# Layer 0 attention: P times V of a group in one burst of eight key blocks in place of two of four

## The edit

Both parts of `pv0` are called behind the second unit of the next group, in place of one behind the second and one behind the fourth. `move` and `joined` follow behind the start of the third unit of that group, in place of the first unit of the group after it; after the loop only the last group is left to move and join.

```diff
--- before.py
+++ after.py
@@ -563,8 +563,9 @@
                     if u + 2 < UNITS:
                         scores0(b, u + 2)
                     transposes(b * T_BATCH + u, att(b, u), u)
-                    if u >= GRP and u % 2 == 1:
-                        pv0(b, u // GRP - 1, u % GRP // 2)
+                    if u >= GRP and u % GRP == 1:
+                        pv0(b, u // GRP - 1, 0)
+                        pv0(b, u // GRP - 1, 1)
                     if fill_of(u) is not None:
                         fill(b, u)
                 pv0(b, GROUPS0 - 1, 0)
@@ -735,12 +736,11 @@
                 for u in range(UNITS):
                     if u > 0 and fill_of(u - 1) is not None and fill_of(u - 1)[0] != "o":
                         fill_hi(b, u - 1)
-                    if u >= 2 * GRP and u % GRP == 0:
-                        move(b, u // GRP - 2)
+                    if u >= GRP and u % GRP == 2:
+                        move(b, u // GRP - 1)
                     p_out(tn + u, u, u // GRP % 2)
                     if u + 2 < UNITS:
                         exp(u + 2, m + u + 2, att(b, u + 2), tn + u + 1)
-                move(b, GROUPS0 - 2)
                 move(b, GROUPS0 - 1)
 
                 act.wait_ge(rb_free, b * R_BATCH + (GROUPS0 + 2))
@@ -980,8 +980,8 @@
                 for u in range(UNITS):
                     if u + 2 < UNITS:
                         row_max(att(b, u + 2), m + u + 2, u + 2)
-                    if u >= 2 * GRP and u % GRP == 0:
-                        joined(b, u // GRP - 2)
+                    if u >= GRP and u % GRP == 2:
+                        joined(b, u // GRP - 1)
                     if u > 0 and fill_of(u - 1) is not None:
                         if u == BLK + 9:
                             dve.wait_ge(y_set, b * KT + KT)
@@ -990,7 +990,6 @@
                         g = u // GRP
                         inverse(att(b, u), u, b * (16 * R_BATCH) + 16 * (g - 1) if g >= 2 else None)
                     p_out(b * T_BATCH + u, u, u // GRP % 2)
-                joined(b, GROUPS0 - 2)
                 joined(b, GROUPS0 - 1)
                 w, cols = own[1], slice(HALF, 2 * HALF)
                 k, n = pv_bank(b, GROUPS0 - 1)
```

## The program it belongs to

```python
def _L0_conv_ref(x, gamma, beta, w_qkv, b_qkv, w_proj, b_proj):   # 8 heads of 64 channels, N = 1024
    x_norm = group_norm(x, gamma, beta)                           # 32 groups
    qkv = jnp.einsum('bchw,oc->bohw', x_norm, w_qkv) + b_qkv[None, :, None, None]
    q, k, v = jnp.split(qkv, 3, axis=1)                           # each (8, 8 heads, 64, 1024)
    attn = jnp.einsum('bhcn,bhcm->bhnm', q, k) * hd ** (-0.5)
    attn = jax.nn.softmax(attn, axis=-1)
    out = jnp.einsum('bhnm,bhcm->bhcn', attn, v)
    proj = jnp.einsum('bchw,oc->bohw', out, w_proj) + b_proj[None, :, None, None]
    return x + proj
# layer 1: the same scheme on the result, with one head of 512 channels
```

## Where the time went without the edit

| what | value |
|---|---|
| median of 3 runs | 3809.29 us |
| profiled execution, its own time | 3809.54 us |
| span of the profile | 3807.7 us |
| granted TensorE clock, mean | 0.968 |
| TensorE matmuls busy | 3469.1 us, 91% |
| VectorE busy | 1971.0 us, 52% |
| ScalarE busy | 1520.4 us, 40% |
| GpSimd busy | 476.1 us, 13% |
| chain that ended last | PE 70%, issue 16%, DVE 8%, DMA 3% |

### Profiler output for the unedited kernel

How to read it: one execution, slowest core, us unless ns; L and a number is a source line. 1 busy time by engine, 2 the same in 40 slices (tenths; PEclk the granted TensorE clock), 3 DMA queues, 4 the chain that set the end, 5 groups by cost and what they waited for, 6 DMA issues and landing times.

```text
span 3807.7 us, 48560 instructions
## 1 busy us (share of the span) xinstructions
PE 3469.1 (91%) x17228; PEld 2577.6 (68%) x17228; DVE 1971.0 (52%) x2856; ACT 1520.4 (40%) x2357; POOL 476.1 (13%) x384
## 2 busy tenths in 40 slices
PE   8997999889998898998989989899899998999988
PEld 6665876658766587665876658766677666776567
DVE  4665336653366534664346644466444663446534
ACT  2654226532365313553145522355224551255511
POOL 0122001220022100221002210022000220002200
PEclk8999999999999999999999989999999999999999
DMA  8123022230222302322022220222202222022121
GB/s 300 45 56 100 4 71 59 45 97 9 65 60 44 97 14 63 58 51 89 15 70 53 51 86 15 83 40 51 86 20 81 45 45 83 25 79 54 37 80 50
DMA packets 149663, 235.75 MB, mean 62 GB/s; under 512 B 83600, under 2 KB 96144, under 8 KB 140688
## 3 DMA queue, kind: packets, MB, share of 16 engines
q1 hardware_dynamic: 149392, 232.22, 22.8%
HBM read 165.83 MB, written 30.70 MB: 52 GB/s over the span
## 4 chain that ended last, share of the span: by engine, by line
PE 70%; issue 16%; DVE 8%; DMA 3%; POOL 1%; ACT 1%; DVEq 0%; POOLq 0%; ACTq 0%; SPq 0%
PE ops L412 17%; PE sps L437 17%; PE ops L494 12%; PE sps L471 12%; PE tps L481 9%; DMA inverse_sums<-rinv 2%; DVE osum L947 1%; PE sps L412 1%; PE tps L412 1%; DVE y L957 1%; DVE pt L931 1%; DMA rb<-inverse_sums 1%; PE sps L399 1%; DVE bst L829 1%; DVE p_even L923 1%
## 5 line engine op out<-in xcount | busy, mean ns | idle before, releaser
L917 DVE TENSOR_REDUCE nmax<-sps 128x1 f32<-128x1024 f32 x512 | 626.2, 1223 | 797.5 <-PE sps L471 790.9
L655 ACT ACTIVATE pr<-sps,nmax 128x1024 f32<-128x1024 f32 x576 | 642.2, 1115 | 468.9 <-DVE nmax L1079 311.5
L481 PE MATMUL tps<-idn,pr 128*128 128x128 f32 x4608 | 614.0, 274 | 49.7 <-DVE p_even L923 36.9
L481 PEld LDWEIGHTS tps<-idn,pr 128*128 128x128 f32 x4608 | 534.3, 140 | 150.9 <-DVE p_even L923 46.3
L412 PE MATMUL ops<-pt,v 128*128 128x512 f32 (+1 forms) x1920 | 376.8, 358 | 44.4 <-DVE y L1090 44.4
L412 PEld LDWEIGHTS ops<-pt,v 128*128 128x128 f32 x1920 | 319.4, 195 | 94.0 <-DVE y L1090 46.0
L412 PE MATMUL sps<-kq,xn 128*128 128x512 f32 x1536 | 362.9, 393 | 0.0
L437 PE MATMUL sps<-pt,xn 128*128 128x512 f32 x1536 | 351.1, 390 | 0.0
L437 PEld LDWEIGHTS sps<-pt,xn 128*128 128x128 f32 x1536 | 288.3, 188 | 60.6 <-DVE kq L894 0.9
L412 PEld LDWEIGHTS sps<-kq,xn 128*128 128x128 f32 x1536 | 284.9, 188 | 57.3
L412 PE MATMUL ops<-xn,wqk 128*128 128x512 f32 x1152 | 291.7, 403 | 15.7 <-DVE y L957 15.7
(11 more groups left out here) (116 smaller groups left out, 3503.7 us busy)
## 6 DMA issues: line engine op xcount, KB each, us to landing
rb<-inverse_sums SPq DMA_DIRECT2D x144, 256.0 KB, 4.8
wqk<-wqk_split SPq DMA_DIRECT2D x32, 1024.0 KB, 7.6
pt<-m_split SPq DMA_DIRECT2D x16, 2048.0 KB, 12.5
xin<-in_x SPq DMA_DIRECT2D x9, 2048.0 KB, 7.7
kq<-kq SPq DMA_DIRECT2D x64, 256.0 KB, 4.0
kb<-kb SPq DMA_DIRECT2D x64, 256.0 KB, 4.0
wp<-wp_split SPq DMA_DIRECT2D x32, 512.0 KB, 7.3
out_x<-y SPq DMA_DIRECT2D x64, 256.0 KB, 2.0
```

Source lines behind the costliest of these rows:

```text
L481: last = nc.tensor.transpose(tps[h][:, j * P:(j + 1) * P], pr[:, i % 2, (4 * h + j) * P:(4 * h + j + 1) * P], idn[:])
L655: nc.scalar.activation(pr[:, i % 2, :], sps[unit[0]][:], ACT.Exp, bias=nmax[:, i % 4:i % 4 + 1], accum_out=rsum[:, i // GRP % 2, i % GRP:i ...
L917: op.tensor_reduce(out=nmax[:, i % 4:i % 4 + 1], in_=src[:], axis=AX.X, op=ALU.max, negate=True).then_inc(maxed, 1)
```

## Timing with the edit

Run time went up by 2.9%.

The changed kernel takes 3917.26 us (median of 4 runs, 3912.76 to 3926.58) against 3808.82 us for the kernel before beside it: the ratio is 1.0288, 95% interval 1.0269 to 1.0307, slower. The profiled execution has a span of 3914.2 us, 106.5 us more than before. The granted TensorE clock is 0.966 on average (0.968 before).

The account below looks back on a forecast made before the run. The prediction took TensorE, 91% used, to set the pace, so only its waits and hand-overs count. Its terms, -36 - 10 + 68 + 33 + 5 = +60 us, led to 3867 us, range 3835 to 3888.

Parts of the forecast that it names:

- Projection groups: In 40 groups with a K or Q projection, transposes wait 1.5 to 1.8 us for VectorE's copy of P: +68 us.
- The saving of a merged burst: On TensorE, a merged pair saves 0.23 us, about 0.3 with one hand-over less; 15 merges in 8 batches: -36 us.
- Output-projection groups: In 32 groups with output-projection fills, three of four blocks, not two, wait for VectorE's addition: 32 x 1.04 = +33 us.
- The end of a batch: A batch's last burst no longer waits 1.49 us for the join, now two blocks after its burst: about -10 us.
- Groups without fills: In 48 groups without fills, three blocks run back to back, with an estimated 0.1 us more wait in each: +5 us.
- The way out named beforehand: After the long burst VectorE has no backlog, transposes wait 0.3 us in projection groups: about 3813 us; faster 4%, within 4%.

## Review

### Why the prediction had the sign right and the size wrong

**The main cause.** The changed kernel is 2.88% slower because TensorE's second burst, 1.9 us at the end of each group, had stood over work of VectorE that TensorE needs next. Moving it forward by two blocks leaves that work uncovered: TensorE does the same instructions, busy 3472 us in place of 3469, and waits more: 108.2 us in place of 45.4 for VectorE's copies, 113.5 in place of 78.1 for its additions. Three kernels bear it out, each against the kernel before on its own chip. With only the five groups of a batch changed whose blocks carry K or Q projections: +1.42%. With only the four changed that carry output projections: +1.05%. With TensorE's order changed everywhere, but the join left where it was: +2.62%. The early join adds the rest, more where single transfers are slow: the changed kernel as a whole was 2.88% slower on one chip and 3.12% on another.

**Projection groups: right.** The prediction said that in 40 groups the transposes behind the fourth block would wait 1.5 to 1.8 us for VectorE's copy, +68 us less about 12 for the merging. The wait is 1.57 us in the trace, the groups are 1.36 to 1.48 us longer and give +58 us; with these groups alone changed the kernel was 54 us slower. The sign that it would be so stood in the profile before: group 0, which has projections and no burst, waited up to 1.6 us for the same copy. The Trainium skill (Perfetto Trace Analysis, section Tensor Engine Instruction (MATMUL, LD_WEIGHTS)) says that VectorE works its queue strictly first in, first out; the trace of the changed kernel agrees: the copy started at 1165.36, only when the projection work from 1163.58 on (1.53 us) and the reciprocal behind it were done.

**The saving of a merged burst: right.** About 0.3 us was forecast. The block that gained a burst grew by 1.72 us, the one that lost it shrank by 2.04 where nothing waited: 0.32 us.

**Output-projection groups: the first failed term.** The prediction took 1.04 us for each further block in which the fill waits for VectorE's addition, +33 us less 10 for merging; the measured change is +41.5 us, and with these groups alone changed the kernel was 40 us slower (34 to 46). The 1.04 us was the idle time before a matmul. The same wait is 1.28 us in the weight-load row of the kernel before:

```profile
1207.91 0.53 PEld L412 LDWEIGHTS ops<-qb,wp 128*128 128x128 f32 x3 [1.28 <-DVE y L957]
1207.91 0.96 PE L412 MATMUL ops<-qb,wp 128*128 128x512 f32 x3 [1.04 <-DVE y L957]
```

The block lengths agree: 4.56 us with a burst, 3.80 without, while a burst adds 2.04 when nothing waits, so 2.04 - 0.76 = 1.28 us. The Trainium skill (Perfetto Trace Analysis, the same section) says that the profiler does not observe a matmul's end but estimates it from the instruction's size and the SBUF delay. Idle time counted from such an end is short by as much as the estimate is late; the two rows above differ by 0.24 us. That is 8 us over 32 groups. The larger part is the last of these groups (11), +2.57 us where the ordinary ones have +0.98 and +1.00, 13 us over the batches. Its join had been in a block without an addition and moved into one where the fill waits behind it: that block takes 4.79 us in place of 3.80, and with the join left late the group is only +1.56 us. Also, in seven of eight batches the transposes after these waits ran slower, in four of them 1.91 us in place of 1.03 at a granted clock of 0.50, the 1.2 GHz level; this makes the block 0.6 us longer on average.

**The end of a batch: the second failed term, wrong in sign.** The prediction booked -10 us because the last burst would no longer wait 1.49 us for the join. The wait did go, but it was not on the path: -10 us was forecast, and the part of the kernel that holds the end of the batches became 13.1 us longer. The timeline of the kernel before, at the end of a batch's attention (last scores at 2668.82):

```profile
2674.89 0.17 DVE L939 RECIPROCAL rinv<-rsum 128x4 f32<-128x4 f32 x1
...
2675.61 1.94 PE L494 MATMUL ops<-p_even,v 128*64 128x512 f32 x8
...
2679.04 3.65 PE L494 MATMUL ops<-p_odd,v 128*64 128x512 f32 x16 [1.49 <-DVE osum L947]
...
2684.70 0.32 SPq L320 DMA_DIRECT2D rb<-inverse_sums  x1
...
2690.29 0.69 DVE L999 TENSOR_TENSOR osum<-osum,rb 64x512 f32<-64x512 f32 x1 [6.24 <-DMA rb<-inverse_sums]
...
2693.75 2.92 PE L529 MATMUL sps<-kq,wp 128*128 128x512 f32 x6 [5.39 <-DVE y L970]
```

And after (last scores at 2745.80):

```profile
2747.80 3.65 PE L494 MATMUL ops<-p_even,v 128*64 128x512 f32 x16
...
2751.38 1.09 PE L481 MATMUL tps<-idn,pr 128*128 128x128 f32 x8
...
2753.57 0.18 DVE L939 RECIPROCAL rinv<-rsum 128x4 f32<-128x4 f32 x1
...
2754.18 3.65 PE L494 MATMUL ops<-p_odd,v 128*64 128x512 f32 x16
...
2763.46 0.32 SPq L320 DMA_DIRECT2D rb<-inverse_sums  x1
...
2769.25 0.69 DVE L998 TENSOR_TENSOR osum<-osum,rb 64x512 f32<-64x512 f32 x1 [7.09 <-DMA rb<-inverse_sums]
...
2772.71 2.92 PE L529 MATMUL sps<-kq,wp 128*128 128x512 f32 x6 [5.29 <-DVE y L970]
```

TensorE's last projections wait at the end of a chain that starts at the last reciprocal and runs through two DMAs: 15.40 us from 2674.89 to 2690.29, and 15.68 us after. A burst of 1.94 us that used to run under this chain, at 2675.61, now comes ahead of the last transposes, so the reciprocal is 1.70 us later after the last scores (6.07, now 7.77). From the last scores to VectorE's addition of the output (y, L970) the mean is 25.7 us against 24.2: +1.5 us in each of 8 batches, +12 us, where -10 had been booked. With the last group alone changed, on another chip, the cost was 3 us with an interval of -1 to +8: the reciprocal came 3.0 us later there, but the way from it to the addition was 2.4 us shorter. So no gain shows on either chip, and the size of the loss is open.

**Groups without fills: near, with a cause not seen.** -5.8 us in 40 groups against a forecast of -9 in 48 (the last group of each batch counted in). But the prediction thought only of where the copy stands, not that the join needs GpSimd to be done with the group before, and GpSimd needs the broadcast reciprocals. The early join takes away two blocks of the time that this chain has. In the changed kernel's first profile the join waited for GpSimd inside the loop only twice, so the near hit was in part luck. On a second chip, changing these five groups cost 1.21% with the early join and -0.01% (-0.11 to +0.10%) with the late one, and the changed kernel as a whole cost 3.12%. There the join waited where a broadcast of reciprocals took 10.0 or 10.5 us in place of about 5: with such a broadcast the group was 4.9 to 6.8 us longer, without it at most 0.4. The kernel before had two broadcasts of 8.9 and 10.3 us at this place, and its late join did not wait.

**The way out named beforehand did not happen.** VectorE does enter the next blocks without a backlog after the long burst, but three blocks on, the backlog is there again: in a block with a projection VectorE has a row maximum of 1.22 us, the projection's 1.53 and the copy's 0.68, and TensorE's block without a burst lasts 1.7 to 1.8 us. Putting the copy ahead of the projection work took 4.3 us a batch from the projection groups and gave nearly as much back in the groups behind them; the kernel with that and the late join was still 2.02% slower. It lies 1.1 points under the changed kernel on the same chip. The sums over the groups of single traces give nearly all of this to the late join (116.3 us for the changed kernel, 85.9 with the late join alone, which ran on another chip, and 82.5 with both); a kernel with the late join alone was not timed on that chip.

Sum of what was measured: 57.7 + 41.5 - 5.8 + 13.1 = 106.5 us; the forecast's terms in the same order were about +56, +23, -9 and -10, for +60. So the two failed terms hold nearly the whole miss: 18 us in the output-projection groups and 23 us in what lies behind the groups, nearly all of it at the end of each batch's attention. The forecast's +60 on 3809 is 3869 us, where 3867 was written.

### What to carry to other kernels

Before work of the busiest engine is gathered into one burst, look at what other engines finish under each piece of it: a piece that covers a backlog is worth its length there, and the merging saves only one hand-over (here 0.32 us against waits of 1.3 to 1.8 us). A wait of that engine counts as a gain only if it lies on the chain that ends the stage; here a 1.49 us wait lay under a 15 us chain of DMAs. When a step of another engine is moved earlier, follow all that it waits for, through the other engines to the DMA, and price it with the slowest of those transfers, not the median: here a few broadcasts took 10 us where 5 was usual, and the two blocks of slack that the early join gave up had hidden them.

### What the runs showed of the hardware

- The same program before took 3808.8, 3827.5, 3830.2 and 3853.2 us in four series on three chips (the second and third on the same one), while the lengths of those groups that an edit left untouched agreed within 0.03 us, groups 7 and 8 apart. What differed lay behind the attention loop: where the last group of a batch was unchanged, the stretch from its last scores to VectorE's addition of the output took 24.2 us on average on the first chip and 25.5 to 27.5 us on the second, each in single traces of kernels that leave this group alone. A difference of a few tenths of a per cent can be read only against the base on the same chip.
- After waits of TensorE within a busy stretch the granted clock fell for a few microseconds: 0.61 for the 3.8 us behind a wait of 3.90 us, and 0.69 for the 5.5 us behind one of 1.68 us, where a burst of 3.65 us took 5.35. The loss from a wait is then larger than the wait. In the attention loop of the kernel before the 1.2 GHz level was granted three times, for 10 us in all, and no burst and no set of transposes was lengthened; in that of the changed kernel eight times, for 27 us.
- Broadcasts of the reciprocals (256 KB, through DRAM) landed 4.7 to 5.1 us after issue at the median of every trace, but a few in each took 7 to 12.6 us, all of them the second, third, thirteenth or fourteenth of a batch's sixteen. Why is not shown.
